# Attention blocks: the first norm, transposes and weight splits of the next block moved into the MLP

**Profile.** One profiled execution on the slowest core, in us unless ns is written; L12 is line 12 of the kernel. 1 busy time (PEld: TensorE's weight loads), 2 busy tenths in 40 slices (PEclk: granted clock), 3 DMA queues, 4 the chain that ended last, 5 costly groups with the idle time before them and its releaser, 6 DMA issues. The chain is left out here.

```text
span 3824.3 us, 56094 instructions
## 1 busy us (share of the span) xinstructions
PE 3057.7 (80%) x18060; PEld 2434.9 (64%) x18061; DVE 2139.5 (56%) x3816; ACT 1362.5 (36%) x1687; POOL 1199.1 (31%) x989
## 2 busy tenths in 40 slices
PE   5748999999989764650399988999899988999653
PEld 2336666666668432430299877998799877998522
DVE  1136656665657352556366666666566666666513
ACT  0147777677730131212123331333223331333210
POOL 0077878777400213442210123002310123002122
PEclk9879999999998876875699998999899998999867
DMA  3254444434210003433210010101010010101035
GB/s 92 78 157 127 123 125 123 129 112 128 83 48 33 30 22 99 132 94 108 78 31 27 31 41 17 45 26 59 17 31 27 31 41 17 45 26 45 23 111 165
DMA packets 169323, 265.59 MB, mean 69 GB/s; under 512 B 71590, under 2 KB 85192, under 8 KB 169205
## 3 DMA queue, kind: packets, MB, share of 16 engines
q1 hardware_dynamic: 66547, 145.14, 11.4%
q0 software_dynamic: 90880, 106.08, 9.9%
q10 hardware_dynamic: 11778, 12.84, 1.1%
HBM read 209.58 MB, written 53.99 MB: 69 GB/s over the span
## 5 line engine op out<-in xcount | busy, mean ns | idle before, releaser
L533 PE MATMUL p_B<-w,hid 128*125 128x512 f32 x1920 | 490.3, 412 | 36.5 <-DVE self_in L591 36.2
L533 PEld LDWEIGHTS p_B<-w,hid 128*125 128x125 f32 x1920 | 362.5, 190 | 154.8 <-DVE self_in L591 41.6
L1832 ACT ACTIVATE b_area<-b_area,b_neg 125x1250 f32<-125x1250 f32 x160 | 214.2, 1339 | 631.3 <-DVE b_neg L2190 631.3
L2032 PE MATMUL b_bank<-self_in,b_probT 125*125 125x128 f32 x3200 | 375.8, 273 | 0.0
L2032 PEld LDWEIGHTS b_bank<-self_in,b_probT 125*125 125x125 f32 x3200 | 365.1, 188 | 3.7
L1992 PE MATMUL b_bank<-b_KT,b_q_parts 128*125 128x512 f32 (+1 forms) x1440 | 320.4, 368 | 22.8 <-DVE b_top L2187 22.8
L2187 DVE CUSTOM_DVE_ANT_0 b_area<-b_bank,b_area 125x1250 f32<-125x1250 f32 x160 | 233.5, 1459 | 178.2 <-PE b_bank L1992 178.2
L1758 POOL TENSOR_TENSOR b_q_parts<-agg,b_q_parts 128x500 fp32r<-128x500 f32 x40 | 46.5, 1163 | 762.6 <-ACT b_q_parts L1827 762.6
L473 POOL DMA_INDIRECT xn<-ends_rows,idx_src x160 | 235.9, 1474 | 137.8 <-issue 71.2
L1992 PEld LDWEIGHTS b_bank<-b_KT,b_q_parts 128*125 128x125 f32 x1440 | 236.5, 191 | 62.8 <-DVE b_top L2187 24.3
L473 POOL DMA_INDIRECT at_dst<-ends_rows,idx_dst x160 | 209.0, 1306 | 48.8 <-issue 48.8
(11 more groups left out here) (380 smaller groups left out, 6473.2 us busy)
## 6 DMA issues: line engine op xcount, KB each, us to landing
b_area<-log_counts SPq DMA_DIRECT2D x40, 610.4 KB
f_w<-in_L_ffn_w ACTq DMA_DIRECT2D x24, 512.0 KB
f_rows<-expert_rows SPq DMA_DIRECT2D x27, 392.0 KB
expert_results<-f_result SPq DMA_DIRECT2D x27, 392.0 KB
attr<-in_attr_T SPq DMA_DIRECT2D x80, 125.0 KB, 2.7
expert_rows<-no_rows SPq DMA_DIRECT2D x40, 206.0 KB
log_counts<-log_pairs SPq DMA_DIRECT2D x10, 610.4 KB
ends_rows<-ends_cur SPq DMA_DIRECT2D x10, 500.0 KB
```

The source lines that it names most:

```text
L533: mm = pe.matmul(pB[:, j % BANKS, :], hid[:, 1 - u, mine, k, j * P:(j + 1) * P], w2[:, other, k, :], start=(k + mine + other == 0), stop=( ...
L1832: act.activation(prob[:, h % 2, :], prob[:, h % 2, :], ACT.Exp, bias=neg[:, h % 2, :], accum_out=den[:, h % 2, :]).then_inc(s_P, 1)
L2032: mm = pe.matmul(att_sum[:, h * DH:(h + 1) * DH], probT[:, h % 2, t, :], V[:, t * D + h * DH:t * D + (h + 1) * DH], start=(t == 0), stop=( ...
```

**Old kernel.**

| | before |
|---|---|
| median of three runs | 3823.42 us |
| profiled execution | 3825.94 us (span 3824.3 us) |
| TensorE matmul busy, share of the span | 3057.7 us, 80% |
| VectorE / ScalarE / POOL busy | 56% / 36% / 31% |
| stretch of the four blocks | about 1862 to 3575 us |
| TensorE busy in 2000 to 2215 us (slots of the first block) | 210.0 of 215 us, clock 0.98 |
| TensorE busy in 2215 to 2285 us (its MLP) | 62.3 of 70 us, clock 0.98 |
| TensorE busy in 2285 to 2306 us (the seam) | 13.8 of 21 us, clock 0.88 |
| TensorE waiting for transposes' input (z of VectorE), 1862 to 3575 us | 49.9 us in 44 waits |
| TensorE waiting for the scores' buffer (maximum of VectorE), 1862 to 3575 us | 22.8 us in 8 waits |

**Computes.**

```python
for i in range(NUM_BLOCKS):        # 4
    y = _cond_layer_norm(x, cond, s1_w[i], s1_b[i], b1_w[i], b1_b[i])
    y = _sparse_attention(y, src, dst, wq[i], bq[i], wk[i], bk[i], wv[i], bv[i], wo[i], bo[i])
    x = x + y
    y = _cond_layer_norm(x, cond, s2_w[i], s2_b[i], b2_w[i], b2_b[i])
    y = jax.nn.relu(y @ m_w1[i] + m_b1[i]) @ m_w2[i] + m_b2[i]
    x = x + y
```

**Change tried.** The first pair's front of block b+1 (statistics, z, modulation, transposes, rounding, low parts) and the splits of its wk, wq and wv are issued inside the MLP of block b; the first block's stand ahead of the loop, and the last block does them once more for data that is not used. The weights of the next block are loaded at the end of a block's transfers. ScalarE rounds wk after the MLP's third pair, and wq, wv and the conditioning after its fourth. POOL subtracts each weight in four pieces of 128 rows x 512, and the powers of the MLP's first pair come ahead of the split of m_w1. VectorE does the statistics and z of MLP pair i+2 ahead of the sums of pair i into x. The last attention rows are turned ahead of the MLP's first transposes on ScalarE and VectorE. The buffers of the transposed parts of both stages are arranged anew. The diff, cut to its core:

```diff
-        zT_a = ((zT[:, :, :], hT[:, :, :]), (by_chunks(in_q[:, 0, :]), by_chunks(in_q[:, 1, :])))
-        zT_m = (zT[:, :, :], by_chunks(in_q[:, 0, :]))
-        hT_parts = (hT[:, :, :], by_chunks(in_q[:, 1, :]))
+        zT_m = (zT[:, :, :], by_chunks(in_q[:, 1, :]))
+        hT_parts = (hT[:, :, :], by_chunks(in_q[:, 0, :]))
+        zT_a = (zT_m, hT_parts)
...
             def body(blk):
                 c0 = NT * blk

-                sp.wait_ge(s_aT, H + c0)
-                for n in ("wq", "wk", "wv"):
-                    load(raw[n], n, blk, w_in["qkv"])
+                sp.wait_ge(s_he, H + c0)
+                sp.dma_start(cols[:, :, :], a["cols"][bass.ds(blk, 1), :, :, :].rearrange("b p s k -> (b p) s k")).then_inc(w_in["rows"], 16)
                 sp.wait_ge(s_Ve, H + c0)
                 sp.wait_ge(s_Qe, H + c0)
-                sp.dma_start(rows["bv"][:, :], a["L1_gnn_bv"][bass.ds(blk, 1), :].broadcast_to([P, D])).then_inc(w_in["qkv"], 16)
+                sp.dma_start(rows["bv"][:, :], a["L1_gnn_bv"][bass.ds(blk, 1), :].broadcast_to([P, D])).then_inc(w_in["rows"], 16)
                 sp.wait_ge(st["a", "bias"], H + c0)
                 sp.dma_start(rows["bo"][:, :], a["L1_gnn_bo"][bass.ds(blk, 1), :].broadcast_to([P, D])).then_inc(w_in["bo"], 16)
-                load_cond("cond1", blk, 2 * blk, w_in["cond_a"])
-                sp.wait_ge(s_he, H + c0)
-                sp.dma_start(cols[:, :, :], a["cols"][bass.ds(blk, 1), :, :, :].rearrange("b p s k -> (b p) s k")).then_inc(w_in["qkv"], 16)
                 sp.wait_ge(s_x2, H + c0)
...
+                following = sp.snap((blk + 1) & (BLOCKS - 1), min_val=0, max_val=BLOCKS - 1)
+                front_weights(following, c0 + NT, 2 * blk + 2)
+
+            def front_weights(blk, c0, before):
+                sp.wait_ge(s_aT, H + c0)
+                sp.sem_inc(gate_sp, 1)
+                for n in ("wk", "wq", "wv"):
+                    load(raw[n], n, blk, w_in["qkv"])
+                load_cond("cond1", blk, before, w_in["cond_a"])
+
+            front_weights(0, 0, 0)
             blocks(sp, body)
...
         def _(pool):
             def rest_of(name, blk):
                 pool.wait_ge(s_high, nth(blk, name))
-                pool.tensor_tensor(low[name], raw[name], high[name].bitcast(F32), ALU.subtract).then_inc(s_low, 1)
-
...
-                    biases(i)
+                for k in range(KC):
+                    pool.tensor_tensor(low[name][:, k, :], raw[name][:, k, :], high[name][:, k, :].bitcast(F32), ALU.subtract).then_inc(s_low, 1)
+
+            def powers(kind, c0, i):
+                for u in range(2):
+                    c = c0 + 2 * i + u
+                    pool.wait_ge(st[kind, "var"], H + c + 1)
+                    pool.tensor_tensor(rstd[:, u, :], var_eps[:, u, :], keep.minus_half[:, :], ALU.pow).then_inc(st[kind, "rstd"], 1)
+
+            def biases(kind, bias, c0, i):
+                for u in range(2):
+                    c = c0 + 2 * i + u
+                    x = X[:, at(2 * i + u, D)]
+                    pool.wait_ge(st[kind, "z"], H + c + 1)
+                    pool.tensor_tensor(x, x, bias[:, :], ALU.add).then_inc(st[kind, "bias"], 1)
+
+            def first_front(blk, c0):
+                rest_of("wk", blk)
+                powers("a", c0, 0)
+                rest_of("wq", blk)
+                rest_of("wv", blk)
...
             def body(blk):
                 c0 = NT * blk
-                rest_of("wk", blk)
                 pool.wait_ge(w_in["bo"], 16 * blk + 16)
                 pool.sem_inc(gate_pool, 1)
-
-                def rest_of_q_and_v():
-                    rest_of("wq", blk)
-                    rest_of("wv", blk)
-
-                stage("a", rows["bo"], blk, c0, rest_of_q_and_v)
+                biases("a", rows["bo"], c0, 0)
+                with pool.Fori(1, PAIRS) as i:
+                    powers("a", c0, i)
+                    biases("a", rows["bo"], c0, i)
...
                     rest_of_queries(i)
+                powers("m", c0, 0)
                 rest_of("m_w1", blk)
+                rest_of("m_w2", blk)
                 pool.wait_ge(w_in["mlp"], 32 * blk + 32)
                 pool.sem_inc(gate_pool, 1)
-                stage("m", rows["m_b2"], blk, c0, lambda: rest_of("m_w2", blk))
+                biases("m", rows["m_b2"], c0, 0)
+                with pool.Fori(1, PAIRS) as i:
+                    powers("m", c0, i)
+                    biases("m", rows["m_b2"], c0, i)
+                first_front(blk + 1, c0 + NT)

             pool.memset(cond_raw[:, :, :], 0.0).then_inc(s_blank, 1)
+            first_front(0, 0)
             blocks(pool, body)
...
+            def round_keys(blk, c0):
+                act.wait_ge(w_in["qkv"], 48 * blk + 48)
                 act.wait_ge(s_wo, H + c0)
                 act.wait_ge(s_O, H + HEADS * c0)
                 round_weight("wk", blk)
-                conds(0)
+
+            def round_front(blk, c0):
                 round_weight("wq", blk)
                 round_weight("wv", blk)
-                act.wait_ge(s_m2, H + c0)
-                turned_a(0, 0)
+                split_cond("a", blk, H + c0)
+                front("a", c0)(0)
+
+            def body(blk):
+                c0 = NT * blk
+
+                act.wait_ge(w_in["rows"], 32 * blk + 32)
+                conds, turned_a = front("a", c0), turn("a", s_K, c0, zT_a)

...
                 act.wait_ge(w_in["mlp"], 32 * blk + 32)
+                turn_att(c0 + NT)
                 turned_m(0, 0)
-                turn_att(c0 + NT)
...
-                with act.Fori(0, PAIRS - 1) as i:
+                with act.Fori(0, PAIRS - 3) as i:
                     back_m(i, lambda: conds_m(i + 1))
                     turned_m(i + 1, 0)
+                for i in (PAIRS - 3, PAIRS - 2):
+                    back_m(i, lambda: conds_m(i + 1))
+                    turned_m(i + 1, 0)
+                    if i == PAIRS - 3:
+                        round_keys(blk + 1, c0 + NT)
+                    else:
+                        round_front(blk + 1, c0 + NT)
                 back_m(PAIRS - 1, lambda: None)
-
+                turn("a", s_K, c0 + NT, zT_a)(0, 0)
+
+            round_keys(0, 0)
+            round_front(0, 0)
+            turn("a", s_K, 0, zT_a)(0, 0)
             blocks(act, body)
...
             def body(blk):
                 c0 = NT * blk

-                pe.wait_ge(s_cw, H + 2 * blk + 1)
-                pe.wait_ge(w_in["qkv"], 80 * blk + 80)
-                modulation("a", c0, 0)
-                transposes("a", c0, 0)
-
...
+                    pe.wait_ge(s_low, KC * nth(blk, "wv"))
+                    pe.wait_ge(s_x2, H + c0)
...
                 def back_m(i, more):
                     if more:
                         modulation("m", c0, i + 1)
+                    else:
+                        pe.wait_ge(st["m", "low"], H + c0 + NT)
+                        pe.wait_ge(s_cw, H + 2 * blk + 3)
+                        modulation("a", c0 + NT, 0)
                     pe.wait_ge(st["m", "zT"], H + c0 + 2 * i + 2)
-                    pe.wait_ge(s_low, nth(blk, "m_w1"))
+                    pe.wait_ge(s_low, KC * nth(blk, "m_w1"))
                     for half in range(2):
                         pe.wait_ge(s_he, H + c0 + 2 * i + half - 1)
                         halves("m_w1", zT_m, half, s_h, lambda: pe.wait_ge(st["m", "low"], H + c0 + 2 * i + 2))
                     if more:
                         transposes("m", c0, i + 1)
-                    pe.wait_ge(s_low, nth(blk, "m_w2"))
+                    else:
+                        transposes("a", c0 + NT, 0)
+                    pe.wait_ge(s_low, KC * nth(blk, "m_w2"))
                     pe.wait_ge(s_he, H + c0 + 2 * i + 2)
                     pe.wait_ge(s_x, H + c0 + NT)
...
                 with pe.Fori(0, PAIRS - 1) as i:
                     back_m(i, True)
                 back_m(PAIRS - 1, False)
-                pe.wait_ge(s_x2, H + c0 + NT)
-
+
+            pe.wait_ge(s_cw, H + 1)
+            modulation("a", 0, 0)
+            transposes("a", 0, 0)
             blocks(pe, body)
+            pe.wait_ge(s_x2, H + NT * BLOCKS)
...
             def body(blk):
                 c0 = NT * blk

-                low_cond(2 * blk)
                 prepare_a, modulate_a = front("a", s_x2, c0)
                 low_a = turn_low("a", s_K, c0, zT_a)
-                prepare_a(0)
-                modulate_a(0)
-                dve.wait_ge(s_m2, H + c0)
-                low_a(0, 0)
-                dve.wait_ge(w_in["qkv"], 80 * blk + 80)
+                dve.wait_ge(w_in["rows"], 32 * blk + 32)
                 dve.sem_inc(gate, 1)
...
                 slots(PAIRS - 1, False, True, ahead_of_mlp)
                 modulate_m(0)
                 rows_done(c0 + NT - 1, HEADS * (c0 + NT) - 1, 1, HEADS - 1)
+                att_low(c0 + NT)
                 low_m(0, 0)
-                att_low(c0 + NT)
+                prepare_m(1)
```

(55 more changed lines are left out.)

**Effect.** Change in run time: -1.6%.

The changed kernel takes 3762.57 us (median of four runs, 3753.97 to 3767.59) against 3824.09 us (four runs of the kernel before), 61.5 us less, a ratio of 0.9839 with a 95% interval of 0.9823 to 0.9855. The profiled execution has a span of 3766.0 us.

What follows compares the result with a forecast made beforehand. TensorE was taken as the limit, standing still at the seams between blocks. Seams 37, less 5 for the extra front, plus 26 in the blocks, gave 58 us and 3765 us; 8 times in 10 between 3740 and 3790.

Steps and rivals of the forecast that it cites:

- Three seams: Between attention blocks: key products follow the last MLP products at once, about 12 us gained per seam, 37 in all.
- new stall: Last MLP pair: TensorE waits for the next block's conditioning, 3 to 5 us and some 2 us at the low clock.
- The front behind the last block: After the last block: the extra front costs about 5 us.
- Four blocks: In each of four blocks, shorter waits and earlier MLP norms together give 6 to 7 us, 26 in all.
- Half a microsecond per pair: MLP pairs: norms issued ahead of the sums save about half a microsecond per pair.
- The wait behind the MLP's first norm: The norm no longer queues behind a 4.5 us subtract that left TensorE 4.97 us idle; 3 to 4 us per block.
- Turning the last attention rows first: End of each block's attention: the earlier turn shortens the 2.66 us wait by 1.4 us.
- slower case: Last MLP pair: late conditioning stalls TensorE over 18 us, low clock, POOL's pieces hold VectorE; about 3835 us; slower overall 0.03.

**Why the prediction was right, and which shares in it were wrong.**

The total was right: 3765 us forecast, 3762.57 measured. The prediction added three terms, 37 - 5 + 26 = 58 us. They are compared below with one profile before and one after. The seam is the time from a block's last MLP product to the next block's first key product, in which TensorE for the most part stands still. The stretch runs from the first key product of block one to the last MLP product of block four, 1702.9 us before and 1650.6 after.

- Three seams were to give 37 us: the gap closes, and a new stall of 3 to 5 us in the last MLP pair, where TensorE waits for the next block's conditioning, costs some 2 us more at the low clock (granted 0.50, 1.2 GHz). Over the three, MLP with seam and the key stage behind it became 41.6 us shorter. Three steps between pairs in each of those MLPs account for some 5 of that (14.6 us before, 14.03 after), which belongs to the norms, so 36 to 37 us are the seams'. The gap of 17.4 us became 0.6 to 1.6. The new stall is 3.5 us (13.9 us in four), and what goes with it, the low clock for the most part, costs 1.5 to 3.4 us each time.
- The front behind the last block, done for nothing, was to cost 5 us. That MLP became 5.4 us longer although its pairs became 1.7 us shorter, so the term is about 7 us. The prediction's own parts (1 us of modulation, a stall of 3 to 5, some 2 at the low clock) also make 6 to 8.
- Four blocks were to give 6.5 us each, 26 in all. The slots, the stage of scores, softmax and values, became 16.2 us shorter and the steps between MLP pairs about 7, together 23. Half a microsecond per pair, for MLP norms ahead of the sums, was right: with the norms put back behind the sums these steps grew by 6.8 us and the stretch by 9.8. A wait of 1.2 us per pair was taken away, but 0.83 us of it reappeared as a wait ahead of the second products. The two shares in the slots were off. The wait behind the MLP's first norm was to lose 3 to 4 us and lost 1.5 (4.97 became 3.44). Turning the last attention rows first was to give 1.4 us; in the first block it took 1.2 us off its wait, and the products behind that wait ran 1.45 us shorter, at the high clock.
- Not in the sum: the first key product comes 7.3 us earlier in the span. No run separates the first front there from the variation outside the four blocks. The stretch alone became 52.3 us shorter, against 58 us forecast for it and 61.5 us between the medians, so the last microseconds of the match are luck.

The step that was mis-sized is the one that gave the gain to the move. The prediction gave the move of the front 32 us (37 less 5). It treated the whole subtract on POOL as a lengthening of the old seam, by a write of z (the normalised rows) of 4.71 us, and gave the pieces no term in the new place. The runs show that this is what the outcome turns on. **The main cause of the measured gain is that VectorE's operations in the two fronts, the MLP's first and the next block's, no longer wait for a whole subtract on POOL, in an order in which their powers do not queue behind a split either.** With whole subtracts put back the changed kernel took 3807.5 us, and the stretch kept 12.1 us of the 52.3: the second z took 4.7 us instead of 1.5, the conditioning's low part 5.4 instead of 2.2, and TensorE's stall in the last MLP pair 9.9 instead of 3.45. The front's move alone, with whole subtracts and the old order of the rest, took 3832.1 us, a ratio of 1.0014, and made the stretch 10.2 us longer: it closed the seams and paid more than that back inside the MLP. The pieces alone took 3812.5 us and shortened the stretch by 8.6. All of the change but the move took 3787.2 us and shortened it by 37.9, with a seam of 14.2 us. So with everything else in place the move adds 14.5 us in the stretch (25 us between the medians), against the 32 forecast; alone it adds nothing. The gains do not add up by parts, and the prediction added them. The move together with the pieces but in the old order of the rest was not run.

The same holds for the wait of 4.97 us in the slots, where TensorE waits for the maximum of the scores behind the MLP's first norm on VectorE. With the powers ahead of the split but whole subtracts it was 6.66 us; with pieces but the powers behind the split, 5.39; with both, 3.44, and 3.39 when the move alone was left out. Either part alone only exchanges a wait for the power against a wait of z. In every kernel with the earlier turn of the last attention rows the other wait is 1.45 us, and 2.66 in every kernel without it; that turn was not run by itself.

The price that the prediction named for the move, conditioning that comes late and stalls TensorE, is real, and 3 to 5 us with some 2 us at the low clock was about right. The stall of over 18 us of its slower case did not come; with whole subtracts it was 9.2 to 9.9 us. With the conditioning split first on ScalarE and VectorE the kernel took 3737.0 us and the stretch became 26.0 us shorter again, 23.8 of them in the four MLPs, where the stall and the slow products behind it had been.

**What to carry to other kernels.**

Before work is moved to hide it, look at what will run beside it on the engines that share something with its own, and price the moved work at its length there: a norm and the conditioning hidden beside subtracts of 4.5 us on POOL cost more than the gaps of 17.4 us that they closed (3832.1 us against 3826.6). Cut a long operation of a helper engine into pieces where short, urgent operations can meet it; the pieces cost half a microsecond or more per weight here (5.0 to 6.1 us for 4.5) and bound a wait to about one piece. And when a moved stage waits for several small inputs, issue first on every engine the one that the bottleneck engine asks for first.

**What the runs showed of the hardware.**

Some VectorE operations that work from SBUF to SBUF waited for the end of a running POOL subtract, whatever their own length: z 4.71 us (0.55 without), the conditioning's low part 5.39 us (1.22), two low parts of hidden rows 4.58 us (1.26), and in the kernel before an operation on one column of 125 reciprocals 4.13 us (0.16). With the front's move alone the conditioning's low part began at 2280.84 us, beside a subtract from 2280.48 to 2285.15, and ended at 2286.24, about its own length behind it. Others were not held, among them the modulation of z, which reads PSUM and took its 0.68 us inside a whole subtract, and the norm's statistics, with one input in SBUF, which took 0.68 us inside another. From the timeline of the kernel before:

```profile
2193.19 4.51 POOL L1719 TENSOR_TENSOR b_m_w_split<-b_m_w,agg_split 128x2048 fp32r<-128x2048 f32 x1 [18.24 <-ACT agg_split L1797]
...
2194.02 0.68 DVE L85 BATCH_NORM_STATS2 b_stats<-xn 125x6 f32<-125x512 f32 x1
...
2210.41 4.57 POOL L1719 TENSOR_TENSOR agg_split<-agg,b_KT 128x2048 fp32r<-128x2048 f32 x1 [11.59 <-ACT b_KT L1797]
...
2210.87 4.13 DVE L2214 SCALAR_TENSOR_TENSOR b_inv<-b_top,b_inv 125x1 f32<-125x1 f32 x1
...
2310.55 4.70 POOL L1719 TENSOR_TENSOR b_area_split<-b_area,b_probT_split 128x2048 fp32r<-128x2048 f32 x1
2310.79 0.68 DVE L2113 SCALAR_TENSOR_TENSOR b_z<-b_bank,b_z 125x512 f32<-125x512 f32 x1
```

POOL waited as well: in the changed kernel the piece that started at 2274.18 us, while the conditioning's low part ran until 2275.30, took 2.26 us where the piece behind it took 1.27.

The Trainium skill, "SBUF — State Buffer", section "SBUF: two separate sides", says that GpSimd and VectorE share one pair of SBUF ports, and that the one that starts first holds it for the whole instruction, on VectorE's side for operations with two SBUF inputs (against a GpSimd operation that reads SBUF) or in a fast two-port mode. The traces agree for the low parts and the reciprocals, which have two SBUF inputs, and for the statistics, which have one. z reads one tensor and two columns from SBUF; it was held too, 4.71 us beside a whole subtract and 1.48 us beside pieces of about 1.3 us, and no run here shows in which mode it ran.

The clock fell behind stalls of a few microseconds. After 2.66 us of idle time in the kernel before, four products of the last projection took 2.07 us, at a granted clock of 0.50 (1.2 GHz). After 1.45 us at the same place in the changed kernel they took 1.19 us at a granted clock of 1.00 (2.4 GHz), which is near the 1.09 us of the next such products.
